# Spreading the empty source nodes of a SAGE gather over 256 zero rows

### What does this kernel compute?

```python
src = jax.random.randint(key2, (25000,), 0, 50000)
dst = (50000 * jax.random.uniform(key3, (25000,)) ** 2.0).astype(int32)   # then both sorted by dst

def _sage_conv(x, src, dst, Wl, bl, Wr):
    msg = x[src]
    summed = segment_sum(msg, dst, num_segments=N_NODES)
    cnt = segment_sum(ones, dst, num_segments=N_NODES)
    mean = summed / maximum(cnt, 1.0)[:, None]
    return mean @ Wl.T + bl + x @ Wr.T      # a node without incoming edges has mean 0

h = relu(_sage_conv(x, ...0)); h = relu(_sage_conv(h, ...1)); h = _sage_conv(h, ...2)
x = layernorm(x + h)
...                                          # edge attention, second layer norm
```

### What was edited?

The tables get 256 zero rows in place of 128, and a node without incoming edges is sent to row EP + (its low byte) in place of row EP. `low_bias[p, a]` holds p + 128 a, the low byte of the nodes that partition p and half a of the node table stand for. For a node with edges the bias is subtracted ahead of the mask and added behind it, so its row stays the same. Two of the instructions of `make_table` carry the bias as a second operation, and each of the two tables has its zero rows written by two stores of 128 rows in place of one.

```diff
@@ -35,6 +19,7 @@
 LAG = 6
 AHEAD = 4
 EARLY = 4
+ZEROS = 256
 DENSE = 5
 LINE = 256
 SORT = P * LINE
@@ -182,7 +167,7 @@
 
     xp = dram("x_prime", (N, D))
     attended = dram("attended", (EP, D))
-    prod_table = [dram(f"mean_product{i}", (EP + P, D)) for i in range(3)]
+    prod_table = [dram(f"mean_product{i}", (EP + ZEROS, D)) for i in range(3)]
     key_row = [dram(f"key_row{w}", (SORT + 2,)) for w in range(2)]
     same_row = dram("same_dst_row", (SORT,), BF16)
     reset_row = dram("reset_src_row", (SORT,), BF16)
@@ -518,7 +503,8 @@
             sp.dma_start(b2[:, :], bl2.rearrange("(a n) -> a n", a=1).to_broadcast([P, D])).then_inc(small_loaded, 16)
 
             for i in range(2):
-                sp.dma_start(prod_table[i][EP:EP + P, :], zrow[:, :]).then_inc(zero_out, 16)
+                for at in range(EP, EP + ZEROS, P):
+                    sp.dma_start(prod_table[i][at:at + P, :], zrow[:, :]).then_inc(zero_out, 16)
             for w in range(2):
                 for at in (0, SORT + 1):
                     sp.dma_start(key_row[w][at:at + 1].rearrange("(a n) -> a n", a=1), zrow[0:1, 0:1]).then_inc(zero_out, 16)
@@ -528,7 +514,7 @@
             for w in range(2):
                 sp.dma_start(key_row[w][1:SORT + 1].rearrange("(p f) -> p f", f=LINE), keyf[:, w, :]).then_inc(keys_out, 16)
             sp.wait_ge(keys_out, 32)
-            sp.wait_ge(zero_out, 16 * 6)
+            sp.wait_ge(zero_out, 16 * (4 + 2 * ZEROS // P))
             for w in range(2):
                 for side in range(2):
                     sp.dma_start(near[:, w, side, :], key_row[w][2 * side:2 * side + SORT].rearrange("(p f) -> p f", f=LINE)).then_inc(near_in, 16)
@@ -692,7 +678,7 @@
             for i in range(3):
                 if i:
                     m_stored.end(pool, f"mean{i - 1}")
-                    pool.wait_ge(zero_out, 16 * 6)
+                    pool.wait_ge(zero_out, 16 * (4 + 2 * ZEROS // P))
                 run(pool, f"mean{i}", [(1, block_of(mean_stage)), (0, mean_gather)], NC)
 
 
@@ -1411,9 +1397,10 @@
                 dve.wait_ge(marks_turned, 2)
                 for a in range(2):
                     link(dve.tensor_scalar(marks_c[:, a, :], bank[a][:, 0:COLS], 1.0, None, ALU.min))
-                    link(dve.tensor_tensor(marks_g[:, a, :], marks_g[:, a, :], marks_r[:, 0:COLS], ALU.add))
+                    link(dve.scalar_tensor_tensor(marks_g[:, a, :], marks_g[:, a, :], low_bias[:, a:a + 1], marks_r[:, 0:COLS],
+                                                  ALU.subtract, ALU.add))
                     link(dve.tensor_tensor(marks_g[:, a, :], marks_g[:, a, :], marks_c[:, a, :], ALU.mult))
-                    link(dve.tensor_scalar(marks_t[:, a, :], marks_g[:, a, :], float(EP), None, ALU.add))
+                    link(dve.tensor_scalar(marks_t[:, a, :], marks_g[:, a, :], low_bias[:, a:a + 1], float(EP), ALU.add, ALU.add))
                     part_i = marks_c[:, a, :].bitcast(I32)
                     link(dve.tensor_scalar(part_i, marks_t[:, a, :], 8, 8, ALU.logical_shift_right, ALU.logical_shift_left))
                     link(dve.tensor_copy(node_table[:, a, 0, :], part_i))
```

### Where does the old version spend its time?

How to read it: one execution, slowest core, us unless ns; L and a number is a source line. 1 busy time by engine, 2 the same in 40 slices (tenths; PEclk the granted TensorE clock), 3 DMA queues, 4 the chain that set the end, 5 groups by cost and what they waited for, 6 DMA issues and landing times.

```text
span 2641.2 us, 42521 instructions
## 1 busy us (share of the span) xinstructions
PE 1787.9 (68%) x9906; PEld 1270.0 (48%) x9906; DVE 1719.1 (65%) x5656; ACT 1142.2 (43%) x2655; POOL 1778.3 (67%) x1895
## 2 busy tenths in 40 slices
PE   4755667988879889676777663888788788770000
PEld 2335665656656656455555453555555555540000
DVE  7777886878767778565555533888788788871000
ACT  7951112545445545132222222776666666640000
POOL 0047775676657666467777777777777777776776
PEclk7558989999999999788888885999999999985555
DMA  0025666899989998544444613455545445433321
GB/s 20 1 65 145 166 158 137 187 175 187 182 173 184 202 176 182 152 139 122 129 134 133 171 59 106 145 158 155 145 139 151 144 147 153 148 95 106 93 92 51
DMA packets 366865, 357.05 MB, mean 135 GB/s; under 512 B 46547, under 2 KB 288862, under 8 KB 366722
## 3 DMA queue, kind: packets, MB, share of 16 engines
q1 hardware_dynamic: 310274, 246.46, 30.9%
q0 software_dynamic: 56448, 109.10, 22.9%
HBM read 232.89 MB, written 129.11 MB: 137 GB/s over the span
## 4 chain that ended last, share of the span: by engine, by line
POOL 23%; issue 21%; DVE 20%; PE 15%; DMA 9%; ACT 8%; DVEq 1%; SPq 1%; POOLq 1%; ACTq 0%
POOL hsrc L672 9%; POOL GX L672 8%; POOL out_dram L726 4%; DVE stats L1347 4%; PE bank L849 4%; DMA GX<-in_x_dram,idx_a 2%; PE bank L923 2%; PE bank L771 2%; PE bank L853 2%; ACT normed L1017 2%; DVE prod L1392 2%; DMA XN<-in_x_dram 2%; ACT hsrc L1062 2%; ACT normed L1018 2%; DVE res L1339 2%
## 5 line engine op out<-in xcount | busy, mean ns | idle before, releaser
L672 POOL DMA_INDIRECT GX<-mean_product,idx_a x392 | 416.2, 1062 | 125.4 <-issue 113.8
L672 POOL DMA_INDIRECT GX<-in_x_dram,idx_a x392 | 378.9, 967 | 117.8 <-issue 109.1
L849 PE MATMUL bank<-h,wt 128*128 128x512 f32 x588 | 328.2, 670 | 1.2 <-ACT h L1036 0.9
L1047 ACT ACTIVATE logv<-mv,eps 128x4 f32<-128x4 f32 x245 | 72.3, 295 | 518.7 <-DVE mv L1352 518.6
L726 POOL DMA_INDIRECT x_prime<-normed,idx_b x196 | 198.5, 1013 | 88.0 <-issue 81.7
L726 POOL DMA_INDIRECT out_dram<-XN,idx_b x196 | 193.1, 985 | 74.7 <-issue 63.4
L672 POOL DMA_INDIRECT hsrc<-x_prime,idx_d x196 | 190.3, 971 | 59.7 <-issue 59.7
L672 POOL DMA_INDIRECT GX<-in_edge_attr_dram,idx_a x196 | 189.3, 966 | 58.6 <-issue 54.1
L672 POOL DMA_INDIRECT hsrc<-x_prime,idx_c x196 | 186.3, 951 | 59.7 <-issue 59.7
L1385 DVE TENSOR_TENSOR_SCAN seg<-flag,seg,hsrc 128x512 f32<-128x512 bf16 x98 | 126.1, 1286 | 115.5 <-ACT hsrc L1062 73.4
L869 PEld LDWEIGHTS bank<-wt,h 128*128 128x128 f32 x1176 | 153.0, 194 | 49.8 <-issue 47.4
(11 more groups left out here) (222 smaller groups left out, 4584.2 us busy)
## 6 DMA issues: line engine op xcount, KB each, us to landing
mean_product<-prod SPq DMA_DIRECT2D x147, 256.0 KB, 4.0
hsrc<-mean_product SPq DMA_DIRECT2D x147, 256.0 KB, 4.3
XN<-in_x_dram SPq DMA_DIRECT2D x98, 256.0 KB, 6.4
x_prime<-normed SPq DMA_DIRECT2D x98, 256.0 KB
XN<-x_prime SPq DMA_DIRECT2D x98, 256.0 KB, 4.5
out_dram<-normed SPq DMA_DIRECT2D x98, 256.0 KB
flag<-same_dst_row SPq DMA_DIRECT2D x147, 128.0 KB, 5.5
XN<-low_row SPq DMA_DIRECT2D x98, 128.0 KB
```

Source lines behind the costliest of these rows:

```text
L672: pool.indirect_dma_start(buf[:, c.slot(U), t, :], None, table, bass.IndirectOffsetOnAxis(ap=idx[:, c.slot(U), t:t + 1], axis=0)).then_inc ...
L849: last = pe.matmul(psum[:, :], wt[:, T_R[i], :], before[:, c.slot(2), :], start=True, stop=not dst_phase)
L1047: act.activation(logv[:, s, :], mv[:, s, :, 1], ACT.Ln, bias=eps[:, 0:1]).then_inc(n_log.of(c), 1)
```

### What were the times without the change?

| | |
|---|---|
| time, median of 3 runs | 2637.8 us (2636.3 to 2638.61) |
| profiled execution, span | 2641.2 us |
| TensorE matmul busy | 1787.9 us (68%) |
| VectorE busy | 1719.1 us (65%) |
| GpSimd busy | 1778.3 us (67%) |
| ScalarE busy | 1142.2 us (43%) |
| gathers of `mean_product` (passes 1 and 2), on GpSimd | 392 of 1062 ns, first at 427.4 us, last at 1053.7 us |

### Faster or slower?

Faster: a run takes 1.1% less time than it did.

The changed kernel takes 2605.97 us (2603.56 to 2609.47 in four runs) against 2637.69 us: a ratio on record of 0.9894, 95% interval 0.9869 to 0.9919 (the two medians alone give 0.9880). By the medians it is 31.7 us faster.

A forecast was written before the change was run, and what follows sets the result against it. It took chunks to be filled by TensorE and its neighbours, plus waits for transfers on nearly full DMA engines. Saving 30 to 35 us of waits and some 8 us at starts, 2637.8 less about 41 gives 2597 us, range 2568 to 2620.

The forecast's parts named there:

- The cause: one zero row that most gathers read: Passes gathering from the mean products: about two thirds of gathered rows are the same 512 bytes, making packets 394 ns.
- The rival, that packets are long because two queues share the engines: Gathers stay as they are, time 2638 to 2641 us; chances 0.07 for within 0.2%, 0.02 for slower.
- The gathers fall to about the 149 ns that they take in pass 0: Gather packets in the two mean-product passes fall from 394 to about 149 ns, or 18% of the engines.
- The load of the engines falls from 92% to some 62%: Sum of the two DMA queues' shares of the 16 engines in the mean-product passes, 92% to some 62%.
- Most of that saving is not on the path: An undisturbed chunk takes 5.72 us, filled by TensorE and its neighbours; the change does not shorten it.
- Waits for late transfers, 30 to 35 us of 49.4: Waits in 89 chunks, 27.4 us on `XN` and 22.0 us on flags; 30 to 35 us counted as saved, part overlapping.
- Some 8 us more at the two starts of a pass, where the buffers are filled: Further saving of some 8 us at the two starts of a pass, where the buffers are filled first.
- The table's instructions and the two more stores cost under 1 us: Added table instructions and two more stores lie in the kernel's head and cost under 1 us.

### Why was the prediction right, and where a step of it missed?

The forecast was 2597 us within 2568 to 2620, faster with a chance of 0.91; the kernel measured 2605.97 us. The gain forecast was 41 us, the measured one 31.7 us. The kernel became faster because the reads that had all gone to one zero row were spread over 256: a gather packet fell from 394 to 144 ns, the DMA engines had room again, and the loads of flags and `XN` that share them were no longer late, which shortened passes 1 and 2 by 31.1 us.

- **The cause: one zero row that most gathers read. Shown.** Every node without incoming edges sent its reader to the same row of zeros. With all of the change kept but every empty node sent to one row again, the kernel took 2632.05 us, a ratio of 0.9997 [0.9976, 1.0018] to the kernel before; with two adjacent rows it took 2607.75 us, with eight 2603.45 us, with 256 2605.97 us. A gather packet (four rows) took 383 to 394 ns with one row and 144 to 163 ns with two, eight or 256 adjacent ones. That some 65% of the nodes are empty follows from how the edges are drawn; no row of a profile shows it, but the packet times do show that the row matters. What makes reads of one row slow isn't shown: with eight rows 16 KB apart, each with an eighth of those reads, packets took up to 378 ns.
- **The rival, that packets are long because two queues share the engines, falls.** Both queues still share them after the change, and a gather packet took 144 ns. The prediction set it aside by the other queue's packets, 47 against 39 ns in the two stages; these differ in size too, 957 against 644 bytes, so the comparison was weak, but its conclusion held.
- **The gathers fall to about the 149 ns that they take in pass 0, on rows drawn at random. Right:** 144 ns.
- **The load of the engines falls from 92% to some 62%. Somewhat off:** 68.3%. The gathers' share fell as forecast, to 18.7%, but the other queue's rose from 44.1% to 49.6%: it moved 6% more packets in the same stretch, and each took 50 ns in place of 47.
- **Most of that saving is not on the path. Right.** Between 480 and 720 us the chain of work of the kernel before holds transfers of flags and of `XN`, the input tiles of the dense layers, with 19.7 and 25.2 us on their way; after, its longest pieces are work of VectorE, ScalarE and TensorE and issue. The step of a chunk that nothing disturbs is 5.7 us, as before, although its packets were long in every stretch.
- **Waits for late transfers, 30 to 35 us of 49.4. Right, in part by luck:** the two passes became shorter by 15.9 and 15.2 us, 31.1 together, and the waits on flags and `XN` went to none. How much of the 49.4 us would be caught up was a judgement without a working, and it differs between executions: with the one row put back in the changed kernel these waits summed to 45.6 us, and the passes were 23.1 us longer than with 256 rows. The loss came in bursts: twelve steps in the two passes took 101.1 us before and 70.5 us after, the others were nearly alike. Late transfers went with full engines: with eight rows 16 KB apart, packets of 214 ns left the engines 77% full and pass 1 at 263.3 us, as short as in the changed kernel, while packets of 378 ns filled them and made pass 2 270.0 us. There SyncE, which issues the flags and `XN`, needed over 0.6 us for 28 of 38 issues, and for none of 82 while the engines had room. The Trainium skill, on its page "DMA: Bandwidth & Descriptors", section "Issuing engines are not separate DMA queues", says that transfers of all issuing engines run on the same 16 DMA engines and interleave. The trace agrees: beside GpSimd's long packets SyncE's loads came late, with waits of 27.4 us on `XN` and 22.0 us on flags, and with short ones these waits were gone.
- **Some 8 us more at the two starts of a pass, where the buffers are filled. Wrong: this term was worth nothing,** and it is nearly all of what the forecast was too low by. Between the last mean of pass 1 and the first of pass 2 lay 37.5 us before and 37.9 us after; from the first gather of a pass to its first mean it took 47.7 and 33.1 us before, 49.0 and 33.4 us after. In the stretch between the passes the next pass runs its first dense chunks one stage behind the other, and VectorE waits for those stages on TensorE as long in both kernels (waiter <- releaser: us in total, times, longest; 754 to 792 us before, then 737.6 to 775.6 us after):

```profile
DVE res L1339 <- PE bank L869: 16.5, 3, 14.4
DVE res L1325 <- PE bank L855: 16.8, 3, 14.9
```

  So the filling of the buffers wasn't what the start waited for.
- **The table's instructions and the two more stores cost under 1 us. Nothing speaks against it:** the first mean of pass 1 came at 474.53 us against 475.05 us.

The rest of the gain in the profiled executions, 33.5 less 31.1 us, lies behind the passes, where nothing was changed. It is within the 6 us by which runs of the changed kernel differ, and isn't explained.

### What carries over to other kernels?

Where an indirect gather has a default row (padding, a missing neighbour, an out-of-range index), count how many of its reads go there; if it is most of them, give it two or more adjacent rows in place of one, since here two already brought 2607.75 us where one stood at 2651.94 us on the same chip. Rows at a distance of 16 KB were not as safe: eight of them left 2615.67 us. The sign in the profile is the time of a packet in the gather's queue (share x 16 x span / packets) set against the same gather with scattered rows: 394 against 149 ns here (packets of the same size). Then ask what shares the engines with it: no engine waited for the gathers themselves within a pass; the price was paid by the flags and loads that share the engines, and where packets of 214 ns left the engines 77% full it was nothing.

### What did the runs show of the hardware that was not expected?

- The effect is not in proportion to the repeats. Going from one row to two took packets from 383 to 163 ns; with eight and 256 adjacent rows they took 145 and 144 ns. An estimate from rows of this case and from those 65% of empty nodes: 65% of 4 rows a packet x 10,990 packets in 560 us is 51 reads a microsecond of the one row; the changed kernel, over the same time, asks for 65% x 4 x 11,648 / 560 = 54. That would fit a row whose reads are served at a rate just under what the kernel asks for, but the rate wasn't measured by itself, and eight rows 16 KB apart, with an eighth of the reads each, speak against it as the only reason.
- Where the rows lie can matter too. Eight rows 16 KB apart took 214 ns a packet in one table and 378 ns in the other, eight adjacent ones 145 ns, 256 rows 16 KB apart 153 ns. The Trainium skill, on its page "DMA: Bandwidth & Descriptors", section "Latency and other measured facts", tells of copies between HBM tensors that reached 207 GB/s at a row pitch of 512 KiB and 103 GB/s at one of 4 MiB, and gives aliasing of HBM channels as an inference. The pitch here is far smaller, and the 256 rows at the same 16 KB were fast; no run here shows which addresses share what.
- What the one row costs differs from chip to chip, and in two of three sets from run to run: the kernel before took 2621.54 to 2647.35 us on one chip and 2643.78 to 2668.41 us on another, though only 2636.3 to 2638.61 us in the four runs beside the change. All runs with two, eight adjacent or 256 rows, in three sets, lie within 2600.67 to 2610.17 us. So two rows gained 44 us on the one chip, by the medians, where eight gained 31 us on the other.
- A late load can cost more than its wait. In the kernel before, TensorE stood idle for 2.37 us ahead of 585.57 us, the second such gap in 11 us, and its next four matmuls on `wt` took 2.85 us where those behind the gap before had taken 1.88:

```profile
578.24 1.88 PE L849 MATMUL bank<-h,wt 128*128 128x512 f32 x4
...
585.57 0.65 PE L771 MATMUL bank<-ident,XN 128*128 128x128 f32 x4 [2.37 <-DMA XN<-in_x_dram]
586.06 2.85 PE L849 MATMUL bank<-h,wt 128*128 128x512 f32 x4
```

  The granted clock was 1.00 of full speed (2.4 GHz) from 578 to 586 us and 0.50 (1.2 GHz) from 587 to 590 us. After the wait of 2.97 us ahead of 577.75 us it had stayed at 1.00, so not every late load does this. The mean granted clock from 480 to 720 us was 0.97 before and 1.00 after, and TensorE's busy time over the whole span fell by 13.8 us with the same matmuls.
